# Ordering the setup by what the embedding needs, adding the down bias on VectorE, and expert loops of 16 tiles in a small language-model tower

## The edit

The setup is put in another order. VectorE does first what the embedding reads (the embedding's weights, the two bias columns in one split, the attention's weights) and signals `embed_ready`; constants for later stages and the split of the output projection come behind it. ScalarE copies the projection's weights and the experts' gate and up biases out of PSUM. The down bias is no longer split into three bfloat16 parts and multiplied on TensorE: a copy of it on every partition is read from DRAM after the last attention, and VectorE adds the expert's slice as it takes the down product out of PSUM. The gate and up products use four PSUM banks in turn and no longer two, with waits on `hh_made` and `y_made` on TensorE. VectorE takes the transposed rows out first in its step. The staged weights `wr` have memory of their own. The expert loops hold 16 tiles in each iteration and no longer 8. In the attention's first step three matmuls are added whose results aren't used (`keep_clock`).

```diff
+UNROLL = 16
...
 # buffers
-        bias_f = sb("bias_f", [NE, 2 * FF + C], F32)
-        bias3 = sb("bias3", [3 * NE, C], BF16)
-        sel3 = sb("sel3", [3 * NE, NE], BF16)
...
-        e_all = late[:, 0:NT * NE].rearrange("p (t e) -> p t e", e=NE)
-        spare = NT * NE
-        wr = late[:, spare:spare + WR * GU].rearrange("p (r n) -> p r n", r=WR)
-        bias_r = late[0:NE, spare:spare + C]
-        bias_m = att_mem[0:NE, 2 * (spare + C):2 * (spare + C) + C]
+        bias_f = late[0:NE, 0:2 * FF]
+        bd_all = late[:, 0:NE * C].rearrange("p (e c) -> p e c", c=C)
+        e_all = lg_all[:, :, 0:NE]
 
         bank = [ctx.enter_context(nc.psum_tensor(f"bank{i}", [P, 512], F32)) for i in range(8)]
+        gu_bank = [bank[0], bank[1], bank[4], bank[5]]
...
 # SyncE
-            sp.dma_start(bias_f[:, 2 * FF:], bd).then_inc(sem("bias_in"), 16)
...
+            sp.wait_ge(sem("attended"), B)
+            sp.dma_start(late[:, 0:NE * C], bd.rearrange("(a e) c -> a (e c)", a=1).to_broadcast([P, NE * C]))\
+                .then_inc(sem("bd_in"), 16)
...
-            steps(sp, 0, 8, 10, XR, NTILE - 1, load_tile)
+            steps(sp, 0, 8, 5, UNROLL, NTILE - 1, load_tile)
...
 # GpSimd
-            steps(pool, 0, 4, 11, XR, NTILE - 1, collect)
+            steps(pool, 0, 4, 5, UNROLL, NTILE - 1, collect)
...
 # TensorE
-            pe.transpose(bank[3][:, 0:C], wproj[:, :], ident[:, :])
+            pe.transpose(bank[4][:, 0:C], wproj[:, :], ident[:, :])
             pe.transpose(bank[3][:, C:C + 8], rows8[:, :], ident[0:8, 0:8]).then_inc(sem("wattn_turned"), 1)
-            pe.wait_ge(sem("identb_made"), 1)
-            pe.wait_ge(sem("bp_split"), 1)
-            pe.transpose(bank[5][0:3, 0:C // 2].bitcast(BF16), col3[:, 0, :], identb[:, :])
-            pe.transpose(bank[5][0:3, C // 2:C].bitcast(BF16), col3[:, 2, :], identb[:, :]).then_inc(sem("bp_turned"), 1)
-            pe.wait_ge(sem("bias_in"), 48)
+            pe.wait_ge(sem("bias_in"), 32)
             for c in range(2 * FC):
                 last = pe.transpose(bank[4][:, P + c * NE:P + (c + 1) * NE], bias_f[:, c * P:(c + 1) * P], ident[0:NE, 0:NE])
             last.then_inc(sem("bias_turned"), 1)
-            pe.wait_ge(sem("setup_done"), 1)
+            pe.wait_ge(sem("identb_made"), 1)
+            pe.wait_ge(sem("bp_split"), 1)
+            for i in range(2):
+                last = pe.transpose(bank[5][0:3, i * C // 2:(i + 1) * C // 2].bitcast(BF16), col6[:, :, i], identb[:, :])
+            last.then_inc(sem("bp_turned"), 1)
+            pe.wait_ge(sem("embed_ready"), 1)
             pe.wait_ge(sem("biases_made"), 1)
...
                 if isinstance(s, int) and s == 0:
+                    keep_clock(3, to=6)
                     pe.wait_ge(sem("vT_made"), 1)
                     pe.wait_ge(sem("bv_made"), 1)
...
-            pe.wait_ge(sem("bias3_made"), 1)
...
                     pe.wait_ge(sem("weights_staged"), j + 1)
+                    after(pe, sem("hh_made"), j - 3)
                     for c in range(2 * FC):
-                        last = pe.matmul(bank[u % 2][:, c * P:(c + 1) * P], wr[:, u % WR, c * P:(c + 1) * P],
+                        last = pe.matmul(gu_bank[u % 4][:, c * P:(c + 1) * P], wr[:, u % WR, c * P:(c + 1) * P],
                                          xgT[:, u % 2, :], start=True, stop=True)
                     last.then_inc(sem("gu_out"), 1)
                 i = j - 2
                 if live(i, NTILE):
                     w = u % 2
                     e = pe.value_load(tmap[0:1, bass.ds(i, 1)], min_val=0, max_val=NE - 1)
-                    if isinstance(j, int) and not live(j, NTILE):
-                        pe.wait_ge(sem("hh_made"), i + 1)
-                        pe.wait_ge(sem("y_made"), i - 1)
+                    pe.wait_ge(sem("hh_made"), i + 1)
+                    after(pe, sem("y_made"), i - 1)
                     yb = bank[6 + w]
-                    pe.matmul(yb[:, 0:C], sel3[:, bass.ds(e, 1)].to_broadcast([3 * NE, P]),
-                              bias3[:, :], start=True, stop=False)
                     for c in range(FC):
                         last = pe.matmul(yb[:, 0:C], hhT[:, w, c * P:(c + 1) * P],
                                          wd[:, bass.ds(e, 1), c, :].rearrange("p a n -> p (a n)"),
-                                         start=False, stop=(c == FC - 1))
+                                         start=(c == 0), stop=(c == FC - 1))
                     last.then_inc(sem("y_out"), 1)
...
-            steps(pe, -2, 3, 11, XR, NTILE + 1, expert_tile)
+            steps(pe, -2, 3, 5, UNROLL, NTILE + 1, expert_tile)
...
 # ScalarE
-            act.wait_ge(sem("cols_made"), 1)
+            act.wait_ge(sem("bias_turned"), 1)
+            act.activation(wprojT[:, :], bank[4][:, 0:C], ACT.Copy).then_inc(sem("wprojT_made"), 1)
+            act.activation(wgu[:, :, 2 * FF:].rearrange("p e c -> p c e"),
+                           bank[4][:, P:P + 2 * FC * NE].rearrange("p (c e) -> p c e", e=NE), ACT.Copy)\
+                .then_inc(sem("biases_made"), 1)
...
+                    after(act, sem("hh_made"), j - 1)
                     for c in range(FC):
-                        last = act.activation(sg[:, u % 2, c * P:(c + 1) * P], bank[u % 2][:, c * P:(c + 1) * P],
+                        last = act.activation(sg[:, u % 2, c * P:(c + 1) * P], gu_bank[u % 4][:, c * P:(c + 1) * P],
                                               ACT.Silu, bias=wr[:, u % WR, 2 * FF + c:2 * FF + c + 1])
...
-            steps(act, -2, 4, 11, XR, NTILE - 1, expert_tile)
+            steps(act, -2, 4, 5, UNROLL, NTILE - 1, expert_tile)
...
 # VectorE; the lines before this are the definition of split, moved up unchanged
+            dve.wait_ge(sem("wemb_turned"), 1)
+            dve.tensor_copy(wembT[:, :, :].rearrange("p n c -> p (n c)"), bank[1][:, 0:NG * C])
+            dve.wait_ge(sem("wattn_turned"), 1)
+            dve.tensor_copy(wT[:, :], bank[2][:, 0:3 * C])
+            chain(dve.tensor_copy(cols8[:, :], bank[3][:, C:C + 8]))
+            split(col6[:, 0, :], col6[:, 1, :], col6[:, 2, :], cols8[:, 6:8], rest_b[:, 0, :], rest_b[:, 1, :])
+            dve.sem_inc(sem("bp_split"), 1)
+            dve.tensor_copy(gain[:, :], cols8[:, 0:3])
+            dve.tensor_scalar(shift[:, :], cols8[:, 3:6], HALF_UP, None, ALU.add)
+            split(wT3[:, 0, :], wT3[:, 1, :], wT3[:, 2, :], wT[:, :], rest[:, :], rest2[:, :])
+            dve.wait_ge(sem("bp_turned"), 1)
+            dve.tensor_copy(bp3[:, :], bank[5][0:3, 0:C // 2].bitcast(BF16))
+            chain(dve.tensor_copy(pb3[:, :], bank[5][0:3, C // 2:C].bitcast(BF16)))
+            dve.sem_inc(sem("embed_ready"), 1)
...
-            dve.wait_ge(sem("wemb_turned"), 1)
-            dve.tensor_copy(wembT[:, :, :].rearrange("p n c -> p (n c)"), bank[1][:, 0:NG * C])
-            dve.wait_ge(sem("wattn_turned"), 1)
-            dve.tensor_copy(wT[:, :], bank[2][:, 0:3 * C])
-            dve.tensor_copy(wprojT[:, :], bank[3][:, 0:C])
-            chain(dve.tensor_copy(cols8[:, :], bank[3][:, C:C + 8]))
-            dve.tensor_copy(gain[:, :], cols8[:, 0:3])
-            dve.tensor_scalar(shift[:, :], cols8[:, 3:6], HALF_UP, None, ALU.add)
-            split(wT3[:, 0, :], wT3[:, 1, :], wT3[:, 2, :], wT[:, :], rest[:, :], rest2[:, :])
+            dve.wait_ge(sem("wprojT_made"), 1)
             split(prT3[:, 0, :], prT3[:, 1, :], prT3[:, 2, :], wprojT[:, :], rest[:, 0:C], rest2[:, 0:C])
-            split(col3[:, 0, 0:1], col3[:, 0, 1:2], col3[:, 0, 2:3], cols8[:, 6:7], rest_c[:, 0, 0:1], rest_c[:, 0, 1:2])
-            split(col3[:, 2, 0:1], col3[:, 2, 1:2], col3[:, 2, 2:3], cols8[:, 7:8], rest_c[:, 2, 0:1], rest_c[:, 2, 1:2])
-            dve.sem_inc(sem("bp_split"), 1)
-            dve.wait_ge(sem("bp_turned"), 1)
-            dve.tensor_copy(bp3[:, :], bank[5][0:3, 0:C // 2].bitcast(BF16))
-            chain(dve.tensor_copy(pb3[:, :], bank[5][0:3, C // 2:C].bitcast(BF16)))
-            dve.wait_ge(sem("bias_turned"), 1)
-            dve.tensor_copy(wgu[:, :, 2 * FF:].rearrange("p e c -> p c e"),
-                            bank[4][:, P:P + 2 * FC * NE].rearrange("p (c e) -> p c e", e=NE)).then_inc(sem("biases_made"), 1)
-            dve.sem_inc(sem("setup_done"), 1)
-            dve.sem_inc(sem("cols_made"), 1)
-
-            dve.wait_ge(sem("bias_in"), 48)
-            chain(dve.tensor_copy(bias3[0:NE, :], bias_f[:, 2 * FF:]))
-            chain(dve.tensor_tensor(bias_r[:, :], bias_f[:, 2 * FF:], bias3[0:NE, :], ALU.subtract))
-            chain(dve.tensor_copy(bias_m[:, :], bias_r[:, :]))
-            chain(dve.tensor_copy(bias3[NE:2 * NE, :], bias_m[:, :]))
-            chain(dve.tensor_tensor(bias_r[:, :], bias_r[:, :], bias_m[:, :], ALU.subtract))
-            chain(dve.tensor_copy(bias3[2 * NE:3 * NE, :], bias_r[:, :]))
-            for i in range(3):
-                chain(dve.tensor_copy(sel3[i * NE:(i + 1) * NE, :], identb[0:NE, 0:NE]))
```

(53 more changed lines are left out.)

## The program it belongs to

```python
# 1. token embedding: three n-gram hashes, three tables of 25000 x 128, then a projection
h = einsum('bsk,dk->bsd', concat(emb_2[ids2], emb_3[ids3], emb_4[ids4]), proj_w) + proj_b    # 16 x 256 x 128
# 2. attention with rounded and clipped ("spike") activations; x = layernorm(h)
qkv = (spike(x) @ Wqkv.T - mean) * rsqrt(var + EPS) * gamma + beta
attn = spike(spike(q) @ spike(k).T)
h = h + spike(attn @ spike(v) * scale) @ Wproj.T + bproj
# 3. mixture of 32 experts, top 2; x = layernorm(h)
probs = softmax(x @ Wgate + bgate); router_w, sel = top_k(probs, 2)
for e in range(32):
    g = silu(x @ Wg[e] + bg[e]) * (x @ Wu[e] + bu[e])       # 128 -> 256
    acc = acc + w_e * (g @ Wd[e] + bd[e])                   # 256 -> 128
h = h + acc
```

## Baseline

| | before |
|---|---|
| median of three runs | 456.74 us |
| the profiled execution, its own time | 457.45 us |
| its span in the trace | 455.6 us |
| PE (TensorE matmul) busy | 372.4 us, 82% |
| DVE (VectorE) busy | 316.0 us, 69% |
| ACT (ScalarE) busy | 248.5 us, 55% |
| POOL (GpSimd) busy | 254.8 us, 56% |
| span at a mean granted clock | 0.924 |

### Its profile

One profiled execution on the slowest core, in us unless ns is written; L12 is line 12 of the kernel. 1 busy time (PEld: TensorE's weight loads), 2 busy tenths in 40 slices (PEclk: granted clock), 3 DMA queues, 4 the chain that ended last, 5 costly groups with the idle time before them and its releaser, 6 DMA issues.

```text
span 455.6 us, 13431 instructions
## 1 busy us (share of the span) xinstructions
PE 372.4 (82%) x3345; PEld 295.1 (65%) x3346; DVE 316.0 (69%) x1423; ACT 248.5 (55%) x662; POOL 254.8 (56%) x303
## 2 busy tenths in 40 slices
PE   2179977786788999999999447999999999999600
PEld 1167655564564456666666327999999999999600
DVE  5857655555577479999997635776777767776457
ACT  0043222222224689999995333777777777777344
POOL 5667777777731002676767760666666566666600
PEclk9999999999999799999995567999999999999955
DMA  2236654646458000111111112332222222220078
GB/s 70 52 104 196 191 168 144 186 125 183 130 167 191 2 1 8 49 45 49 42 47 51 53 49 55 93 90 88 79 82 77 80 84 81 68 46 19 0 292 261
DMA packets 49757, 43.24 MB, mean 95 GB/s; under 512 B 7591, under 2 KB 45108, under 8 KB 49728
## 3 DMA queue, kind: packets, MB, share of 16 engines
q1 hardware_dynamic: 41568, 28.06, 22.0%
q0 software_dynamic: 8160, 14.84, 10.4%
HBM read 30.08 MB, written 14.81 MB: 99 GB/s over the span
## 4 chain that ended last, share of the span: by engine, by line
PE 56%; DVE 13%; DMA 12%; issue 9%; POOL 5%; ACT 2%; SPq 1%; DVEq 0%; POOLq 0%; ACTq 0%
PE bank L682 18%; PE bank L696 10%; DMA grams_mem<-in_L_tok_emb,ids 9%; PE bank L466 3%; PE bank L545 3%; PE bank L618 3%; POOL regions L419 2%; PE bank L705 2%; PE bank L476 2%; POOL grams_mem L372 2%; PE bank L585 2%; PE bank L488 2%; PE bank L564 2%; PE bank L529 1%; PE bank L639 1%
## 5 line engine op out<-in xcount | busy, mean ns | idle before, releaser
L428 POOL DMA_INDIRECT results<-row_mem,pair_i x95 | 93.3, 982 | 68.2 <-issue 50.2
L372 POOL DMA_INDIRECT grams_mem<-in_L_tok_emb,ids x96 | 91.2, 950 | 35.8 <-issue 23.2
L682 PE MATMUL bank<-row_mem,att_mem 128*128 128x128 f32 x760 | 102.5, 279 | 0.0
L682 PEld LDWEIGHTS bank<-row_mem,att_mem 128*128 128x128 f32 x760 | 94.2, 195 | 0.3
L1270 DVE SCALAR_TENSOR_TENSOR gramsT_mem<-bank,att_mem,gramsT_mem 128x128 f32<-128x128 f32 x190 | 57.9, 346 | 42.8 <-ACT gramsT_mem L836 37.5
L836 ACT ACTIVATE gramsT_mem<-bank,att_mem 128x128 f32<-128x128 f32 x190 | 59.5, 364 | 49.1 <-PE bank L682 49.1
L419 POOL DMA_INDIRECT regions<-row_mem,slot x64 | 62.2, 971 | 26.6 <-issue 16.0
L696 PE MATMUL bank<-wd,gramsT_mem 128*128 x380 | 63.5, 290 | 0.0
L844 ACT ACTIVATE att_mem<-wgu_mem 128x516 f32 x95 | 60.0, 632 | 0.2 <-issue 0.2
L1084 DVE TENSOR_SCALAR att_mem<-bank 128x512 bf16<-128x512 f32 x64 | 43.8, 685 | 10.4 <-PE bank L545 9.7
L696 PEld LDWEIGHTS bank<-wd,gramsT_mem 128*128 128x128 f32 x380 | 49.9, 192 | 1.6 <-issue 0.2
(11 more groups left out here) (240 smaller groups left out, 675.2 us busy)
## 6 DMA issues: line engine op xcount, KB each, us to landing
grams_mem<-regions SPq DMA_DIRECT2D x95, 66.0 KB, 1.8
wgu_mem<-in_L_ffn_Wg SPq DMA_DIRECT2D x16, 256.0 KB
wgu_mem<-in_L_ffn_Wu SPq DMA_DIRECT2D x16, 256.0 KB
wd<-in_L_ffn_Wd SPq DMA_DIRECT2D x16, 256.0 KB
wgu_mem<-results SPq DMA_DIRECT2D x8, 512.0 KB, 7.7
regions<-pad_row SPq DMA_DIRECT2D x1, 2112.0 KB, 12.5
out_h<-h_all SPq DMA_DIRECT2D x8, 256.0 KB, 5.1
grams_mem<-in_L_tok_emb,ids POOLq DMA_INDIRECT x96
```

What stands on the lines that cost most here:

```text
L372: pool.indirect_dma_start(grams[:, u, n, :], None, emb[n], bass.IndirectOffsetOnAxis(ap=ids[:, i, n:n + 1], axis=0))\
L428: pool.indirect_dma_start(results, bass.IndirectOffsetOnAxis(ap=pair_i[:, u, :], axis=0), yy[:, u % YR, :], None, bounds_check=NPAIR - 1, ...
L682: last = pe.matmul(bank[u % 2][:, c * P:(c + 1) * P], wr[:, u % WR, c * P:(c + 1) * P], xgT[:, u % 2, :], start=True, stop=True)
```

## A guess before measuring

GpSimd's issues were taken to pace the embedding, and TensorE, without idle time, the experts. Sum: 456.7 - 1.8 (setup) - 0.8 (attention) - 5.7 (bias) - 0.7 (edges) + 0.5 (waits) = 448.2 us; predicted 448.5, 8 in 10 between 443.5 and 455.

## Timing with the edit

The edit saved 2.5% of the run time.

The changed kernel took 445.19 us, the median of four runs (444.26 to 446.51), against 457.25 us for the kernel before (the median of four runs). The ratio is 0.9746, with a 95% interval of 0.9703 to 0.9789: about 12 us less. The profiled execution took 446.51 us, with a span of 444.7 us. It is the longest of the four, so the trace shows 10.9 us of the gain.

The account below looks back on a forecast made before the run.

Parts of the forecast that it names:

- The main cause: Expert loop: TensorE has no idle time, so removing the down bias's matmul was the largest forecast gain, 5.7 us.
- The 0.5 us set aside for the new waits on TensorE: Expert loop: new waits on TensorE may cost a little, counted as 0.5 us added to the time.
- The size of the bias product: Expert loop: the bias matmul occupies 0.06 us of TensorE's stream, not its row's 0.22; 95 x 0.06 = 5.7 us.
- The loops' edges: Expert loop: fewer loop edges, at 0.12 us each, give 0.7 us.
- VectorE's slack: Expert loop: VectorE waits 0.43 us per tile, enough for a register load and the same copy as an add.
- Setup: Setup and embedding: an earlier VectorE signal shortens GpSimd's waits for transposes; at most 3.0 us back, 1.8 us counted.
- The estimate that tile 0's rows land near 21 us: Setup: tile 0's third gather, issued at 17.06, lands near 21, so the transpose then meets its own data.
- Attention: Attention's start: new filler in TensorE's pause for VectorE may keep the clock up; 0.8 us counted.
- the two outcomes named: Attention: the new filler may keep the clock up and save about 2 us, or do nothing.
- The new bias read: Drain: the new 2 MB bias read falls beside it and should stay hidden.

## Looking back

### Why the forecast came out right, and which step of it was off

The forecast was 448.5 us with a range of 443.5 to 455; the kernel took 445.2 where it had taken 457.2. The main cause was named: the down bias no longer occupies TensorE in the expert loop. With the product back on TensorE, and VectorE's addition, its register load and its table gone again, the kernel took 451.0 us. The move of the bias is thus worth 5.9 of the 12 us, and the expert tile went from 1.45 back to 1.56 us. The forecast's drop of 8.2 us was short of the 12 measured, and of the 10.9 in the trace: the expert loop gave 7.1, the setup and the embedding 2.9, the attention 0.8 and the end 0.5, less 0.4 in the drain between attention and experts. The 0.5 us set aside for the new waits on TensorE weren't seen: in the steady tile TensorE's weight loads follow each other without a gap.

**The size of the bias product was off.** The forecast took 0.06 us a tile, the distance from the start of the bias product to the start of the down product, and got 5.7 us. The product cost 0.11 us a tile, 10.3 us over the loop before anything else. The step that failed is the one from the starts of two products to the price of the first. Each product needs a load of weights, and the loads begin 0.11 us apart: 14 loads in a tile of 1.56 us before, 13 in one of 1.45 us after. The bias product streamed for 0.06 us and the first down product behind it waited for its load and took 326 ns, where the three behind it, and all four without the bias product, take 275. The Trainium skill, "TensorE: Matmul & The Clock Gate", section "LDWEIGHTS (loading the stationary operand)", has a load of weights take its columns divided by 1.2 in ns, by which an estimate for 128 columns is 107 ns. The traces agree, with loads that begin 0.11 us apart; no run changed the width of a load.

**The loops' edges went the other way.** The forecast counted 0.7 us of gain from fewer iterations, from edges of 0.12 us each. An edge is the place where an engine branches back to the top of its loop. In the changed kernel one of TensorE costs 0.56 to 0.78 us and one of VectorE 0.2 to 0.49, and together such stalls past the eighth tile cost 3.7 us, against 1.6 before. By luck this and the error above nearly cancel: 94 tiles x 0.11 = 10.3 us, less 2.1 for the dearer stalls and about 1.2 for a slower start of the loop, are close to the 7.1 us measured for the loop, against a net 5.9 forecast. The first eight tiles took 0.4 us beyond steady ones before and 0.6 to 1.6 in the runs of the changed kernel and its variants; why is open. The dear edge belongs to the faster tile and not to the longer body. With the bias product back and bodies of 16 tiles an edge cost nothing. That run had no register load on VectorE; without this load and without the bias product, at 1.45 us a tile, TensorE's edges cost 0.27 to 0.39 us. At the fast tile with bodies of 8 it cost 0.54 to 0.75 us (0.6 mostly), there were ten of them, and the kernel took 450.6 us. The bodies of 16 tiles are thus worth 3.3 us of the loop, and mostly because the tile got faster: at 0.12 us an edge they would be worth the 0.7 forecast. What makes the edge dear lies in the engines' own streams of instructions, TensorE's above all. With TensorE's register load and the address from it taken out (each tile then uses the same expert's down weights) TensorE's stalls were gone, the loop was 4.1 us shorter and the kernel took 441.8 us; whether the load or the use of its address matters stays open. The Trainium skill, "Runtime: NRT & Kernel Launch", section "Instruction fetch mechanics", has a taken branch wait for its target when that lies outside a window of two pages; halving the body left the cost where it was, and how much of 0.56 us is such a wait no run here shows.

**VectorE's slack was counted right and valued wrong.** The forecast said that 0.43 us of waiting would take in the register load. It did: the load fills 0.31 us of each tile, and the steady tile is 1.45 us with the load and without it. Before, VectorE had waited for ScalarE there. But the slack had also hidden VectorE's own branch and a part of TensorE's. Without the load (each tile then adds the same expert's bias) VectorE's stalls went, TensorE's fell from 0.56 to 0.39 us or less, and the stalls beyond the eighth tile were 1.3 us.

**Setup.** Forecast 1.8 us, at most 3.0; the embedding ended 2.9 us sooner. The path was right: the late first transpose had held up GpSimd, whose two waits of 1.66 and 1.91 us for a transpose became one of 0.85. The estimate that tile 0's rows land near 21 us was too late, they landed at 19.6, and of the 3.57 us of waiting all but 0.85 went. The forecast gave the gain to the reordered setup and to engines free sooner for the first copies. The order of VectorE's work isn't what did it: with the old order put back the kernel took 444.4 us and the embedding ended within 0.1 us of the same time. The work taken off VectorE is what is left: its first copy of transposed rows began at 24.00 us before and at 20.59 after, and at 21.53 with the split of the down bias back, when the embedding ended 0.6 us later. The rest of the 2.9 us wasn't parted.

**Attention.** Forecast 0.8 us, measured 0.8 in the profiled execution. The figure stood between the two outcomes named, 2 us and nothing, so that it was met so closely is chance. In the attention's first steps the granted clock over nine microseconds was 0.62 before, 0.62 with the added filler taken out, and 0.81 to 1.00 with it in. Beside the two executions without it, the stage was 0.7 to 2.7 us shorter in the six with it; the times alone (446.1 us without the filler, 445.2 with it) don't decide.

**The new bias read was nearly hidden**, not wholly, as the forecast had it. The table of down biases, 2 MB from DRAM, takes 8.1 us to land beside the drain, the end of the attention ahead of the experts. There ScalarE waited 2.6 us for a scatter's DMA before it could write the next rows (us in total, times, longest), and GpSimd's scatter of these rows came 1.99 us behind the one ahead of it and not the usual 1.27:

```profile
ACT row_mem L790 <- DMA regions<-row_mem,slot: 2.6, 1, 2.6
```

```profile
250.98 0.96 POOL L422 DMA_INDIRECT regions<-row_mem,slot  x1 [0.30 <-issue]
...
252.97 0.96 POOL L422 DMA_INDIRECT regions<-row_mem,slot  x1 [0.62 <-POOL row_mem L408]
```

The wait of ScalarE, 2.6 to 3.2 us, stands in all six executions with the read, and in neither without it (the kernel before and the run with the bias product). The whole drain doesn't show it clearly: from the last head product to GpSimd's last scatter it was 23.9 us before, 24.3 after, and 24.7 in the run with the bias product, where one scatter took 1.78 us for the usual 0.96. What the read costs in the whole can't be told within that spread; of what the attention gained, 0.4 us was lost again in the drain.

### What to carry to other kernels

Price a small product in a stream of others by its weight load too, not by the distance between two products' starts: here the loads set the pace, at 0.11 us each, and the product behind was the slower for it. When work is moved from a full engine to one with slack, ask what the slack was hiding: here loop branches and register loads cost little until the engines' streams were tight, and then fewer iterations, or one register load fewer, paid. A reordered setup pays only where the work, and not its data, comes last.

### What the runs showed of the hardware

A branch back of a loop cost TensorE 0.12 us at 1.56 us a tile, nothing at the same 1.56 us in a kernel without VectorE's register load, and 0.54 to 0.78 us at 1.45 us a tile, whether the body held 8 or 16 tiles; taking one register load and its address out of each tile of TensorE's list made it nothing again. A register load occupied VectorE for some 0.31 us without an instruction in the profile. TensorE's weight loads of 128 columns began 0.11 us apart, 13 in a tile of 1.45 us and 14 in one of 1.56 us, so a bfloat16 product of 128 columns ahead of float32 products cost 0.11 us of the stream, though it streamed for 0.06. And the granted clock differed by execution: with the same filler, in the same nine microseconds, its mean was 0.81 in three runs and 1.00 in three.
